# Last half's down products in f32, a warm-up from constant zeros, and a different share of the first splits

### What is the reference?

```python
# layer 0: x = x + (1-sg) * sum_e g_e * ((silu(x@Wg[e]) * (x@Wu[e])) @ Wd[e]) + sg * shared(x)
# layers 1 and 2: x = x + gelu MLP with chosen output columns;  x = x + x @ W[cat] + b[cat]
# layer 3:
def _gated_ffn(x, wi0, wi1, wo):
    return gelu(x @ wi0) * (x @ wi1) @ wo
share_out  = _gated_ffn(x, sWi0, sWi1, sWo)                    # shared expert
expert_out = _gated_ffn(x, Wi0[label], Wi1[label], Wo[label])  # expert of the sequence
gate_in = concat([expert_out[:, 0], share_out[:, 0]])          # first token of each sequence
w = softmax(relu(gate_in @ g0) @ g1)
x = x + expert_out * w[:, 0] + share_out * w[:, 1]
```

### Which lines change?

The diff does five things. The down products of the second token half (tiles 8 to 11) become one f32 matmul each, on unsplit weights that a new transfer puts into `last_w` (a buffer of layer 2 that is free by then), so the high and low parts of that half are no longer made. The gate's exponentials and its normalization for the last group each stand one tile earlier on VectorE. The sum of x and the scaled expert output is made by GpSimd for sequences 2 and 3, by VectorE for 0 and 1 as before. The warm-up reads a constant of zeros instead of a buffer written by VectorE, and has eight matmuls instead of seven; ScalarE's first activation reads that constant as well. Of the first group of x, GpSimd makes high parts of columns 320 to 511 only; VectorE makes the low parts of all 512 columns.

```diff
-WARM_UP = 7
+WARM_UP = 8
...
+        zeros = nc.const_aps.tensor(0.0, (P, P))
...
+        last_w = wcat[:, 0, :, :].rearrange("p j n -> p (j n)")
...
             load_cats(7)
+            sp.wait_ge(l2_ready, NG - 1)
+            sp.dma_start(last_w, wsets[ROUNDS][:, 2 * F:3 * F]).then_inc(last_w_in, 16)
...
             pool.tensor_copy(xhi[:, X0:GT], xT[:, X0:GT]).then_inc(x0_rest_hi, 1)
-            pool.wait_ge(x0_rest_hi, 1)
-            pool.tensor_tensor(xlo[:, X0:GT], xT[:, X0:GT], xhi[:, X0:GT].bitcast(F32), ALU.subtract) \
-                .then_inc(x0_rest_lo, 1)
...
             scale(1)
+
+            pool.wait_ge(last_scaled, 4)
+            pool.tensor_tensor(part[:, 1, 2:4, :], last_e[:, 1, 2:4, :],
+                               sorted_x(LAST)[:, 2 * P:4 * P].rearrange("p (j n) -> p j n", j=2), ALU.add) \
+                .then_inc(last_sum_ok, 1)
...
-            sc.wait_ge(zero_ok, 1)
-            sc.activation(act[0:1, 1, 0:1], act[0:1, 0, 0:1], ACT.Silu)
+            sc.activation(act[0:1, 1, 0:1], zeros[0:1, 0:1], ACT.Silu)
...
-                    if k >= 8:
-                        half_hi(k, 1, k - 8)
                     if k == 9:
                         gate_tanh(NPAIR, GB, 2 * GB)
...
+                if g == 0:
+                    ve.wait_ge(x0_rest_hi, 1)
...
-            ve.memset(act[:, 0, 0:P], 0.0).then_inc(zero_ok, 1)
...
-            x_lo(0, X0)
+            x_lo(0)
...
                     if k == 8:
                         gate_relu(NPAIR, GB, 2 * GB)
-                        half_lo(8, 1, 0)
                     if k == 9:
                         gate_max(NPAIR, GB, 2 * GB)
-                        half_lo(9, 1, 1)
+                        gate_exp(NPAIR, GB, 2 * GB)
                     if k == 10:
-                        gate_exp(NPAIR, GB, 2 * GB)
-                        half_lo(10, 1, 2)
-                    if k == 11:
                         gate_norm(NPAIR, GB, 2 * GB)
-                        half_lo(11, 1, 3)
...
             def last_out(j):
-                ve.wait_ge(z_done, 4 + 3 * GB + j // 2 + 1)
+                ve.wait_ge(*((last_sum_ok, 1) if j >= 2 else (z_done, 4 + 3 * GB + 1)))
...
             last_out(0)
             last_out(1)
-            last_sum(1)
             last_out(2)
             last_out(3)
...
-                    pe.matmul(psG[1][:, 0:P], act[:, 0, 0:P], act[:, 0, 0:P], start=True, stop=True)
-
-            pe.wait_ge(zero_ok, 1)
+                    pe.matmul(psG[1][:, 0:P], zeros, zeros, start=True, stop=True)
+
             keep_busy(WARM_UP)
...
             def half_down(h, c):
 
-                pe.wait_ge(slo, 4 * LAST + 4 * h + c + 1)
-                if (h, c) == (0, 0):
+                if h == 1:
+                    pe.wait_ge(mul3, 8 * LAST + 8 + c + 1)
+                    if c == 0:
+                        pe.wait_ge(last_w_in, 16)
+                    pe.matmul(psY[0][:, HW:GT], last_w[:, c * P:(c + 1) * P], hid[:, c, 0:HW],
+                              start=c == 0, stop=c == FC - 1).then_inc(d_done, 1)
+                    return
+                pe.wait_ge(slo, 4 * LAST + c + 1)
+                if c == 0:
                     pe.wait_ge(s_out, LAST)
...
```

More of the change, by code:

```diff
@@ L217, in build_kernel @@
         xhi_done, xlo_done = sem("xhi_done"), sem("xlo_done")
-        x0_rest_hi, x0_rest_lo, x1_split = sem("x0_rest_hi"), sem("x0_rest_lo"), sem("x1_split")
-        zero_ok = sem("zero_ok")
+        x0_rest_hi, x1_split = sem("x0_rest_hi"), sem("x1_split")
         first0_hi, first_hi, first_lo = sem("first0_hi"), sem("first_hi"), sem("first_lo")
@@ L242, in build_kernel @@
                                                   sem("gate_act"))
-        last_scaled = sem("last_scaled")
+        last_scaled, last_w_in, last_sum_ok = sem("last_scaled"), sem("last_w_in"), sem("last_sum_ok")
         z_done, o_done = sem("z_done"), sem("o_done")
@@ L643, in l3_slot, with half_hi @@
                         gate_tanh(mix)
-            def half_hi(k, h, c):
+            def half_hi(k, c):
                 sc.wait_ge(mul3, 8 * LAST + k + 1)
-                if h == 0:
-                    reach(sc, d_done, 4 * LAST + (c - 3 + TL0))
-                sc.activation(shid(c, 0)[:, h * HW:(h + 1) * HW], hid[:, k % 4, 0:HW], ACT.Copy).then_inc(shi, 1)
+                reach(sc, d_done, 4 * LAST + (c - 3 + TL0))
+                sc.activation(shid(c, 0)[:, 0:HW], hid[:, k % 4, 0:HW], ACT.Copy).then_inc(shi, 1)
             def last_group():
@@ L661, in last_group @@
                     if k == 2:
-                        half_hi(1, 0, 0)
+                        half_hi(1, 0)
                     if k in (3, 5, 7):
-                        half_hi(k, 0, k // 2)
+                        half_hi(k, k // 2)
                     if k == 3:
                         gate_tanh(NPAIR - 1, 0, GB)
-                    if k >= 8:
-                        half_hi(k, 1, k - 8)
                     if k == 9:
@@ L694, in split_lo, with x_lo @@
                 ve.tensor_tensor(dst, value, hi.bitcast(F32), ALU.subtract).then_inc(done, 1)
-            def x_lo(g, width=GT):
+            def x_lo(g):
                 ve.wait_ge(xhi_done, max(g, 1))
+                if g == 0:
+                    ve.wait_ge(x0_rest_hi, 1)
                 ve.wait_ge(x_in[g], 16)
-                cols = slice(g * GT, g * GT + width)
+                cols = slice(g * GT, (g + 1) * GT)
                 split_lo(xlo[:, cols], xT[:, cols], xhi[:, cols], xlo_done)
@@ L1090, in _, with half_lo @@
             l3_slot(NG - 2, 0, NPAIR - 2)
[L1092 to L1095, removed]
+            def half_lo(k, c):
+                ve.wait_ge(shi, 4 * LAST + c + 1)
+                split_lo(shid(c, 1)[:, 0:HW], hid[:, k % 4, 0:HW], shid(c, 0)[:, 0:HW], slo)
             def last_columns():
@@ L1147, in last_group @@
                     if k == 2:
-                        half_lo(1, 0, 0)
+                        half_lo(1, 0)
                         gate_relu(q, 0, GB)
@@ L1154, in last_group @@
                     if k == 4:
-                        half_lo(3, 0, 1)
+                        half_lo(3, 1)
                         gate_weights(q, 0, GB)
                     if k == 6:
-                        half_lo(5, 0, 2)
+                        half_lo(5, 2)
                         for j in range(GB):
@@ L1163, in last_group @@
                         mix6_expert(1)
-                        half_lo(7, 0, 3)
+                        half_lo(7, 3)
                         mix6_expert(2)
@@ L1190, in last_out @@
                                         op0=ALU.mult, op1=ALU.add).then_inc(o_done, 1)
[L1192 to L1197, removed]
+            ve.wait_ge(last_scaled, 2)
+            ve.tensor_tensor(part[:, 1, 0:2, :], last_e[:, 1, 0:2, :],
+                             last_x[:, 0:2 * P].rearrange("p (j n) -> p j n", j=2), ALU.add).then_inc(z_done, 1)
             ve.wait_ge(d_done, TL0 + 4 * LAST + 8)
@@ L1242, in slot @@
                         pe.wait_ge(xlo_done, 1)
-                        pe.wait_ge(x0_rest_lo, 1)
                         pe.matmul(bank_[0][:, :], whi, xlo[:, 0:GT], start=False, stop=True).then_inc(done, 1)
@@ L1490, in half_down @@
             def half_down(h, c):
-                pe.wait_ge(slo, 4 * LAST + 4 * h + c + 1)
-                if (h, c) == (0, 0):
+                if h == 1:
[7 more added lines that the diff above has]
+                if c == 0:
                     pe.wait_ge(s_out, LAST)
-                cols = slice(h * HW, (h + 1) * HW)
-                three(psY[0][:, cols], wset(1, 0, 2, c), wset(1, 1, 2, c), shid(c, 0)[:, cols], shid(c, 1)[:, cols],
+                three(psY[0][:, 0:HW], wset(1, 0, 2, c), wset(1, 1, 2, c), shid(c, 0)[:, 0:HW], shid(c, 1)[:, 0:HW],
                       c == 0, c == FC - 1).then_inc(d_done, 1)
```

### What did one profiled run look like?

One profiled execution on the slowest core, in us unless ns is written; L12 is line 12 of the kernel. 1 busy time (PEld: TensorE's weight loads), 2 busy tenths in 40 slices (PEclk: granted clock), 3 DMA queues, 4 the chain that ended last, 5 costly groups with the idle time before them and its releaser, 6 DMA issues.

```text
span 798.0 us, 13679 instructions
## 1 busy us (share of the span) xinstructions
PE 791.4 (99%) x3812; PEld 666.8 (84%) x3812; DVE 610.0 (76%) x1267; ACT 463.9 (58%) x837; POOL 57.7 (7%) x116
## 2 busy tenths in 40 slices
PE   9999999999999999999999999999999999999997
PEld 7888888888888888888888888888889998888996
DVE  7988787788788788778778878878873366786776
ACT  6665655565566556556556656656564446656653
POOL 2300000000000000000000000001001122071500
PEclk9999999999999999999999999999999999999999
DMA  9000201003200000500100240000114552214301
GB/s 305 26 1 2 80 1 41 0 1 119 81 1 25 15 0 0 199 1 0 40 0 0 79 147 1 0 1 1 66 45 167 198 185 80 80 39 147 106 1 54
DMA packets 17478, 46.58 MB, mean 58 GB/s; under 512 B 3252, under 2 KB 12036, under 8 KB 15108
## 3 DMA queue, kind: packets, MB, share of 16 engines
q1 hardware_dynamic: 16980, 45.52, 16.3%
q10 hardware_dynamic: 432, 0.39, 0.1%
HBM read 35.42 MB, written 10.49 MB: 58 GB/s over the span
## 4 chain that ended last, share of the span: by engine, by line
PE 98%; DVE 1%; ACT 0%; issue 0%; DVEq 0%; ACTq 0%
PE psG L1211 10%; PE psG L1212 10%; PE psG L1213 10%; PE psU L1211 10%; PE psU L1212 10%; PE psU L1213 10%; PE psY L1211 10%; PE psY L1212 10%; PE psY L1213 10%; PE psY L1289 4%; PE psX L1298 1%; PE psG L1254 0%; PE psG L1371 0%; PE psU L1371 0%; PE psY L1413 0%; DVE hid L1139 0%
## 5 line engine op out<-in xcount | busy, mean ns | idle before, releaser
L500 ACT ACTIVATE act<-psG 128x512 f32<-128x512 f32 x288 | 172.2, 598 | 236.2 <-PE psG L1213 226.7
L741 DVE TENSOR_TENSOR hid<-act,psU 128x512 f32<-128x512 f32 x288 | 197.6, 686 | 108.4 <-ACT act L500 104.1
L694 DVE TENSOR_TENSOR rbuf<-hid,rbuf 128x512 fp32r<-128x512 f32 x288 | 197.4, 685 | 0.0
L506 ACT ACTIVATE rbuf<-hid 128x512 fp32r<-128x512 f32 x288 | 179.8, 624 | 1.6 <-DVE hid L741 1.5
L1211 PE MATMUL psG<-xhi,rbuf 128*128 128x512 f32 (+1 forms) x359 | 138.6, 386 | 0.0
L1211 PE MATMUL psU<-xhi,rbuf 128*128 128x512 f32 (+1 forms) x359 | 137.2, 382 | 0.0
L1212 PE MATMUL psG<-xhi,rbuf 128*128 128x512 f32 (+1 forms) x359 | 137.2, 382 | 0.0
L1213 PE MATMUL psG<-xlo,rbuf 128*128 128x512 f32 (+1 forms) x359 | 137.2, 382 | 0.0
L1213 PE MATMUL psU<-xlo,rbuf 128*128 128x512 f32 (+1 forms) x359 | 137.1, 382 | 0.0
L1212 PE MATMUL psU<-xhi,rbuf 128*128 128x512 f32 (+1 forms) x359 | 137.1, 382 | 0.0
L1211 PE MATMUL psY<-rbuf 128*128 128x512 f32 x288 | 112.2, 389 | 0.0
(11 more groups left out here) (172 smaller groups left out, 753.0 us busy)
## 6 DMA issues: line engine op xcount, KB each, us to landing
rbuf<-w_split SPq DMA_DIRECT2D x9, 1536.0 KB, 6.3
w_split<-h SPq DMA_DIRECT2D x4, 2048.0 KB, 10.0
raw<-in_wsets SPq DMA_DIRECT2D x9, 768.0 KB, 5.5
ebuf<-in_w SPq DMA_DIRECT2D x4, 1024.0 KB, 5.3
wcat<-in_W SPq DMA_DIRECT2D x32, 64.0 KB, 2.1
out_x<-h SPq DMA_DIRECT2D x30, 64.0 KB, 1.6
xT<-in_xt SPq DMA_DIRECT2D x7, 256.0 KB, 5.8
raw<-in_w SPq DMA_DIRECT2D x2, 768.0 KB, 5.3
```

Source lines behind the costliest of these rows:

```text
L500: sc.activation(act[:, c % 2, :], psG[c % 2][:, :], ACT.Silu).then_inc(silu_done, 1)
L506: sc.activation(ring((s - 1) // FC % 2, k, 0), hid[:, k, :], ACT.Copy).then_inc(hi_done, 1)
L694: ve.tensor_tensor(dst, value, hi.bitcast(F32), ALU.subtract).then_inc(done, 1)
L741: ve.tensor_tensor(hid[:, c, :], act[:, c % 2, :], psU[c % 2][:, :], ALU.mult).then_inc(mul_done, 1)
```

### What were the times without the change?

| what | value |
|---|---|
| time, median of 3 runs (lowest to highest) | 800.62 us (799.97 to 800.93) |
| the profiled execution: its own time | 800.22 us |
| the profiled execution: span in the trace | 798.0 us |
| granted TensorE clock, mean | 0.998 |
| TensorE (matmul) busy | 791.4 us, 99% |
| VectorE busy | 610.0 us, 76% |
| ScalarE busy | 463.9 us, 58% |
| GpSimd busy | 57.7 us, 7% |
| chain that ended last | TensorE 98%, VectorE 1%, ScalarE 0%, issue 0% |

### Faster or slower?

New time over old: 0.9984, so close to no change.

The changed kernel takes 799.00 us (median of 20 runs, 798.54 to 799.91), the kernel before 800.39 us in the same runs: 1.39 us less, ratio 0.9984 with a 95% interval of 0.9977 to 0.9990.

The account below looks back on a forecast made before the run. The prediction took a chain of small VectorE, ScalarE and TensorE steps to bound the tail, and TensorE's gapless stream the head. Tail 1.15 us gained, head 0.1 lost: about 1.05 less, 799.6 us, range 798.8 to 800.4.

Parts of the forecast that it names:

- the tail's gain: Tail: last output ends near 794.65 instead of 795.80, 1.15 us gained.
- Earlier weights: Tail: gate weights ready near 791.95, one microsecond sooner; ScalarE's scalings then end near 793.1.
- The sum on GpSimd: Tail: the second sum goes to GpSimd beside the first two outputs; 256 columns should take 0.8 us.
- The f32 products don't set that end: Tail: f32 down products don't bound it; 256 columns take about 0.44 us, the last product should land near 793.05.
- The head: Kernel start: one more warm-up matmul costs 0.43 us, no memset returns about 0.2, clock perhaps 0.1; net 0.1 lost.
- the 0.1 us for the clock: Head: an earlier rise of the clock perhaps returns 0.1 us.
- four low parts behind the shared expert's last up product: Tail before: VectorE makes four low halves between that product and the last output, three ahead of the gate weights.
- sixteen warm-up records: Head: these take 3.96 us, a matmul (two records) about 0.43 us.
- The strongest way to slower: Head delayed by 0.43 us while GpSimd's sum at twice the estimate holds up outputs: 801.0 us; chance of slower 0.05.

### Why was the prediction right?

The prediction was 799.6 us, 1.05 less than the 800.62 then known (the median of twenty runs is 800.39); measured were 799.0 us, 1.39 less than before. Direction and mechanism of the tail's gain were right and its size too small: 1.15 us were forecast there, 1.51 measured. That the sum came out so near is in part luck. The tail also began 0.33 us earlier in the changed kernel's trace, and the part of the time that lies outside the span grew by some 0.25; neither was in the sum, and the two nearly cancel.

**The main cause.** The gain lies in the tail, and it comes from three parts together: the f32 down products, the gate's exponentials and normalization one tile earlier, and the second sum on GpSimd. From the first product of the shared expert's second token half (tile 8) to the end of VectorE's last output the kernel took 8.49 us before and 6.98 after. The change of the tail without that of the head took 798.94 us against 800.36. The f32 products alone shortened the stretch by 0.23 us only, and the new order of the gate's steps with GpSimd's sum, on split products, by 0.04. Together they gave 1.51. With f32 products in place, moving the gate's steps was worth 8.26 - 7.35 = 0.91 us, and GpSimd's sum on top of it 7.35 - 6.98 = 0.37. The unsplit products are what makes this possible. With split products and the new order the weights started 4.54 us behind the stretch's first product and were of no use: ScalarE began to scale at 5.89, behind tile 11's high part, and TensorE's last down product began at 6.50, behind tile 11's low part. In the changed kernel ScalarE begins to scale at 4.39, 0.2 us behind the weights, and the last down product ends at 5.73.

**Earlier weights: right, mis-sized.** The prediction had the gate weights ready one microsecond sooner, and didn't say what that microsecond is made of. They started 4.19 us behind the stretch's first product instead of 5.47, so 1.28 us sooner. Of these, 1.24 lie between the start of tile 10's product on VectorE and that of the weights (1.98 us before, 0.74 after). Three things no longer stand there: the exponentials (0.57 us), tile 10's low part (0.34) and tile 11's product (0.33). The exponentials went ahead of tile 10's product, where VectorE otherwise sits idle (0.55 us with the f32 products and the gate's steps in their old place), and they delay that product by 0.1 us at most.

**The sum on GpSimd: right.** 256 columns were reckoned at 0.8 us and took 0.72, against 0.42 on VectorE. The GPSIMD Engine Reference of the Trainium skill (section "Elementwise — side-by-side cycle accounting") has a ratio of 1.96 for an addition of 2048 columns; here it is 1.7 at 256. The sum ran beside the first two outputs and ended at 793.31, as those ended, so that it cost nothing: the four outputs took 1.22 us in one run.

**"The f32 products don't set that end": wrong at the margin.** Their landing was foreseen at 793.05 us. With the tail's start 0.33 us earlier that is 792.72, and the trace has 792.71. One product of 256 columns was put at 0.44 us and took 0.43, against 0.12 for one split matmul, 3.6 times as much. The page FP8 and Floating Point Precision of the Trainium skill (section "TensorE Precision Notes") lists four passes for true FP32; the measured ratio lies near that. But as the weights came sooner than thought, the products were the last thing that the outputs waited for: VectorE sat idle 0.28 us for them. The end is now set by TensorE, which streams through the last tiles with one wait of 0.2 us; before it was set by the alternation of VectorE and ScalarE.

**The head: 0.1 us lost was forecast, and neither a loss nor a gain can be shown.** The prediction took TensorE to stream from the warm-up into the first product, so that one matmul more would delay everything by 0.43 us, less 0.2 for the earlier start and perhaps 0.1 for an earlier rise of the clock. The warm-up began 0.28 us earlier, and the first real product at 4.75 us against 4.71, so that little of the 0.43 was left. That product needs x's high part, which comes behind the transfer of x: it was ready at 4.68 us against 4.62. In all eight kernels that were traced the first product begins 0.05 to 0.15 us behind the last piece of that high part, at 4.71 to 4.92 us with the old head and at 4.65 to 4.89 with the new one. No run shows the 0.1 us for the clock. The trace's record of the full clock begins at 5.2 us in the changed kernel and at 6.2 in the kernel before, but over the eight kernels at 4.7 to 7.1 us with the old head and at 3.7 to 7.0 with the new one. The first product of tile 4, the fifth, started at 10.64 us against 11.00, and over the eight kernels at 10.80 to 11.55 with the old head and 10.64 to 11.31 with the new one, so that one pair of traces settles nothing. The tail's earlier start of 0.33 us rests on the same pair.

In the measured time the head brought nothing: 799.00 us with it and 798.94 without. The head's change alone took 800.94 us against 800.36, although its last output ended 0.12 us earlier, as SyncE waited 0.8 us longer for the last stores. The median span is 0.4 us shorter with the head than without (796.6 against 797.0), of which 0.27 lie behind the last output (2.24 against 2.51 us in the traces), but the part of the time that lies outside the span is 0.4 longer (2.47 against 2.04 us).

**Two readings of the trace before.** The prediction has VectorE make four low parts behind the shared expert's last up product. Two of the four (789.19 and 790.43) are made before that product, which starts at 791.07; that three of the four stand ahead of the gate weights is right. Its 3.96 us for sixteen warm-up records would be 0.50 us a matmul, as the end of the last one is modelled; the records start 0.21 us apart, so that its 0.43 holds.

**The strongest way to slower** was a whole matmul of delay at the head and a GpSimd sum at twice its price. Neither came: the first product began 0.04 us later, and the sum took 0.72 us of the 0.8 reckoned.

### What carries over to other kernels?

Where a tail runs on small steps of several in-order engines, one part of a change can be worth almost nothing by itself: here 0.23 and 0.04 us apart and 1.51 together. Look for the step that every engine still has standing ahead of the critical one, and move the critical steps into the room as soon as it is made. For a gain of a microsecond measure the stretch in the trace too: here the wait for the last stores and the part of the time outside the span each differed by 0.8 us from kernel to kernel.

### What did the runs show of the hardware that was not expected?

- The part of the time that lies outside the span differs from kernel to kernel more than from run to run. It was 2.15 to 2.28 us in 33 runs of the kernel before, 1.93 to 2.16 with the tail alone, 2.15 to 2.58 (median 2.47) in the changed kernel, 2.53 to 2.61 with the f32 products alone and 1.76 to 1.87 with the order alone. The changed kernel gains 1.5 us in the median span (798.1 to 796.6) and gives some 0.25 of it back there. What it consists of stays open.
- The last four stores, of 64 KB each, kept SyncE waiting 1.5 us in six of eight kernels and 2.3 us in two, with the same stores issued by the same engines. That is as much as the span of the kernel with the changed head alone is longer than that of the kernel before (798.9 us against 798.1, medians). The cause stays open.
- TensorE's first products of 512 columns follow one another at 0.42 to 0.43 us, then at 0.23, the steps of its 1.2 and 2.4 GHz levels, with the engine running warm-up matmuls from 0.82 or 1.10 us on. In the changed kernel the third product came 0.24 us behind the second (5.26 and 5.50 us). With the gate's steps put back, and the same head, five products (starting from 4.65 to 6.50 us) still went at the slow step. The trace's first record of the granted clock, which is of the full clock, fits this: it begins at 5.2 us in the one and at 7.0 in the other. Ahead of it the trace has no such record, so that the 1.00 that the profile prints for these microseconds is no measurement. On this the page TensorE: Matmul & The Clock Gate of the Trainium skill ("What's actually happening") calls the ramp run-variable, and these runs agree.
- A copy of 512 columns on GpSimd took 1.17 us in the changed kernel, where it started in the same moment as a subtraction of VectorE with both operands in SBUF. In the seven other kernels VectorE was in a product with one operand in PSUM when it started, and it took 0.61 to 0.62. That the subtraction is the cause fits this, but wasn't tried by itself. The low part behind it ended late enough to hold TensorE at the fifth tile, where two products came 0.28 and 0.34 us behind the one ahead of them instead of 0.23.
